# The q/k/v stage of a graph-attention and transformer kernel: the next stage's first steps in it, its transposes one entry later, and a weight split in pieces in the stage before

## The chip, the cores and the metric

One core of a Trainium2 chip runs the whole program. The time is device microseconds (us) of that core, from one launch; the program runs several stages one after another, with a barrier of all engines between them. The engines are PE (TensorE: matmuls; PEld are its weight loads), DVE (VectorE), ACT (ScalarE), POOL (GpSimd) and SP (SyncE, which here only issues DMAs). They have queues of their own and wait for each other on semaphores.

## What is computed

A graph attention over 4096 rows (2 x 2048, width 512) is followed by a transformer block with 16 heads of 32 columns. Of the block, only the head matters here:

```
h = layernorm(x, g1, be1);  h = h * (1.0 + scale_msa) + shift_msa
qkv = (h @ Wqkv + bqkv).reshape(B, L, 3, H, HD)
attn = softmax(einsum('blhd,bmhd->bhlm', q, k) * HD ** -0.5)      # B 2, H 16, L 2048, HD 32
out = einsum('bhlm,bmhd->blhd', attn, v).reshape(B, L, D) @ Wproj + bproj
```

Every softmax is taken with the row's maximum subtracted, so each row's maximum must be known before its first exponential.

## The kernel before

All is float32, with products of matmuls split: a number goes as a high part (rounded to the matmul's format) and a low part (the rest), and three passes of products are added.

**Stages.** Setup, graph (from about 129 us), q/k/v (from 476), attention (from 800.8), projection, MLP.

**graph_phase** runs over 32 tiles of 128 rows. Per tile POOL splits x (L589, L592), turns the mask to floats (L590, L594) and makes the mask's terms (L576 to L581); PE makes scores; DVE masks them, subtracts the maximum (L676 to L681) and divides (L689) around ACT's exponential (L619); PE transposes the weights (L744), ACT copies them (L623), and PE applies them. DVE's L657 makes the new rows, which SP stores; SP's loads of a later tile stand behind that store. On the side Wqkv is loaded in 4 chunks of 128 x 1536 and split: ACT makes the high part on tiles 8 to 11 (L629), POOL the low part on tiles 10 to 13 (L600). At tile 18 SP loads the first rows of the q/k/v stage into the memory in which the weight was staged.

**qkv_phase** runs over 8 chunks of 512 rows. Each chunk follows the list ORDER: 8 entries q (one 128 x 512 piece of q or k: 12 matmuls, L1000; ACT's L897 and L898 take it out, DVE's L937 makes the low part, SP stores it), 4 entries v (12 matmuls, DVE's L945, a store), and 4 entries h, which prepare the next chunk: 4 transposes on PE (L959), ACT's L878 and L879, DVE's L924. Ahead of its chunk's entries DVE normalises the next chunk (`norm`, ending with L914 at line 914), and the first h waits for that. PE, ACT and DVE go through the same list, each in its own queue.

When half of the rows (chunks 0 to 3, the first batch) are stored, SP loads the first two heads back in 12 DMAs of 256 KB (L848, L849; `heads_q`, `heads_k`), at the beginning of chunk 4. From then on, PE computes scores of the first 1024 rows of these two heads and DVE takes their maxima: 64 uses of 128 x 512 (L971, L920) in two PSUM banks, put behind entries of chunks 4 to 7, the first behind entry 10 (q5) of chunk 4.

**attention_phase** takes heads in pairs g, in two halves n of 1024 rows, each of 16 steps with 4 score tiles. PE makes the scores transposed (L1447), with the negated maxima as two more rows of q (high and low part) against two rows of ones in k, so that the maximum is subtracted in the matmul; ACT takes the exponential into one of 8 `prob` buffers (L1330); PE multiplies by v (L1415). Sums of the exponentials are built by POOL's adds (L1263) and, for some steps, by DMAs into `gathered` (the first plain, from SP; the next two adding, from POOL); PE finishes them (L1421). Beside this run PE's and DVE's maxima for later halves (L1400, L1345), 24 tiles (LEAD 6 x 4) ahead.

At its start the stage has 24 tiles of half 1 to do ahead, and the rows of half 0: DVE reduces the 64 maxima to 16 columns (`top_of(0)`), PE transposes them (L1406), DVE splits them (`parts(0)`), and SP writes them into q by 4 small DMAs (`rows(0)`, L1146), behind 8 large loads and ahead of 8 loads that the projection needs much later (Wproj, gates, biases, heads; L1187 to L1191). PE's first score waits for these rows and, on `cleared`, for POOL's memsets of ones (the row of ones of each of two k tiles, L1222).

Of the kernel before, what the change touches and what calls it, by code (L numbers as in the profile page):

```python
# [461 lines left out]
def graph_phase(nc, io, keep):  # L462

    with ExitStack() as ctx:
# [39 lines left out]
        w_loaded, w_hi, w_lo = m.sems("w_loaded", DC), m.sem("w_hi"), m.sem("w_lo")  # L504
        stage, W, x_rows = keep["q_stage"], keep["q_W"], keep["q_x"]
        first_x = m.sems("first_x", 2)
        W_LOAD, W_HIGH, W_LOW, X_LOAD = 3, 8, 10, 18
# [3 lines left out]
        def per_batch(eng, body):  # L511

            for t in range(NT):
                body(t, t % 2, t // NB, t % NB)

        @block.sync
        def _(sp):
# [19 lines left out]
            def body(t, s, b, tb):  # L537
# [13 lines left out]
                if t == X_LOAD:  # L551
                    sp.wait_ge(w_lo, DC)
# [12 lines left out]
        def _(pool):  # L565
# [17 lines left out]
            def body(t, s, b, tb):  # L583
# [21 lines left out]
        def _(act):  # L605
# [11 lines left out]
            def body(t, s, b, tb):  # L617
# [8 lines left out]
                if W_HIGH <= t < W_HIGH + DC:  # L626
                    c = t - W_HIGH
                    act.wait_ge(w_loaded[c], 16)
                    nc.scalar.activation(W[:, 0, c, :], stage[:, c, :], ACT.Identity).then_inc(w_hi, 1)  # L629
# [154 lines left out]
def qkv_phase(nc, io, keep):  # L784

    with ExitStack() as ctx:
# [25 lines left out]
        heads_loaded, m_done, m_read = m.sem("heads_loaded"), m.sem("m_done"), m.sem("m_read")  # L812
        block = m.block()
# [19 lines left out]
        def _(sp):  # L833
# [5 lines left out]
            def body(i, s):  # L839
# [10 lines left out]
                for kind, j in ORDER:  # L850
# [4 lines left out]
                    elif kind == "v":  # L855
                        sp.wait_ge(v_ready, i * 4 + j + 1)
                        sp.dma_start(io["v_d"][bass.ds(i * 512 + j * P, P), :], vs[j % 2]).then_inc(v_stored[j % 2], 16)
            for i in range(NCH):
                body(i, i % 2)
            for x in q_stored:  # L860
                sp.wait_ge(x, 16 * 2 * NCH)
            for x in v_stored:
                sp.wait_ge(x, 16 * 2 * NCH)

# [40 lines left out]
        def _(dve):  # L905
# [12 lines left out]
            def maximum(q):  # L918
                dve.wait_ge(m_done, q + 1)
                nc.vector.tensor_reduce(first_mx[:, q // 4, q % 4:q % 4 + 1], pM[q % 2][:], AX.X, ALU.max).then_inc(m_read, 1)  # L920
# [31 lines left out]
        def _(pe):  # L952
# [12 lines left out]
            def maximum(q):  # L965
                if q == 0:
                    pe.wait_ge(heads_loaded, 12 * 16)
                if q >= 2:
                    pe.wait_ge(m_read, q - 1)
                h, t, mc = q // 32, q // 4 % 8, q % 4  # L970
                nc.tensor.matmul(pM[q % 2][:], first_q[0:3 * HD, h, t * P:(t + 1) * P], first_k[0:3 * HD, h, mc * 512:(mc + 1) * 512],  # L971
# [36 lines left out]
def attention_phase(nc, io, keep):  # L1008

    with ExitStack() as ctx:  # L1010
# [7 lines left out]
        EARLY = 4  # L1018
# [59 lines left out]
        for q in range(EARLY):  # L1078
            fill((1, q))
        fill("turned 0")  # L1080
        for q in range(EARLY, LEAD * 4):
            fill((1, q))
# [22 lines left out]
        def exps(g, step):  # L1105
            return turns_of[g, step, 3] + 1

# [23 lines left out]
        def _(sp):  # L1131
# [53 lines left out]
            rows(0)  # L1185
# [6 lines left out]
            for n in range(2 * NG):  # L1192
# [9 lines left out]
                else:  # L1202
                    sp.wait_ge(cleared, 3 + U)
# [14 lines left out]
        def _(pool):  # L1218
            nc.gpsimd.memset(ones[:], 1.0).then_inc(cleared, 1)
            for k in range(U):  # L1220
                pool.wait_ge(cleared, 1 + k)
                nc.gpsimd.memset(raw(ks[k][KD:KD + 2]), 1.0).then_inc(cleared, 1)  # L1222
            for i, tile in enumerate((keep["p_heads_r"], keep["p_zt"])):
                pool.wait_ge(cleared, 1 + U + i)
                nc.gpsimd.memset(raw(tile), 0.0).then_inc(cleared, 1)
            pool.wait_ge(cleared, 3 + U)
# [878 lines left out]
```

## Time and profile before

| | us |
|---|---|
| median of 3 runs (3308.21 to 3312.79) | 3310.24 |
| the profiled run | 3309.95 |
| its span, from the first to the last instruction | 3308.2 |
| PE busy | 3173.0 (96%) |
| DVE busy | 1947.7 (59%) |
| POOL busy | 1620.3 (49%) |
| ACT busy | 1568.8 (47%) |
| mean granted clock of PE | 0.981 |

The rows that are read stand in a section of their own below. In a timeline a row has start, length, engine, line, operation, tile written <- tiles read, count, and in brackets how long the engine had been idle and who ended that. In a row of waits stand who waited <- for whom, the sum, the number and the longest. A matmul's own length is longer than its share of a series, as matmuls overlap. The granted clock is 1.00 for 2.4 GHz and 0.50 for 1.2 GHz.

### The profile page before, as it was taken

To read this page: it belongs to the slowest core of one execution; us is meant where nothing else is said; L and a number is where in the kernel's file an instruction comes from. 1 tells how busy PE (TensorE), PEld (TensorE's weight loads), DVE (VectorE), ACT (ScalarE), POOL (GpSimd) and SP (SyncE) were. 2 spreads that over 40 slices of the span, in tenths; PEclk is the share of its full clock that TensorE was granted. 3 is DMA by queue.
4 is the path that set the end of the run, shared out by engine and by line. 5 is a ranking of instruction groups with operands and counts; after the bars stand their busy time and mean duration, and the time that the engine had idled before them with its cause. 6 is when DMAs were issued, how large, how long until landed. Compare 5 with 4: busy or idle time off the path is not lost. (4 is left out here: it accounts for less than half of the span.)

```text
span 3308.2 us, 44377 instructions
## 1 busy us (share of the span) xinstructions
PE 3173.0 (96%) x16788; PEld 2165.2 (65%) x16788; DVE 1947.7 (59%) x3352; ACT 1568.8 (47%) x2879; POOL 1620.3 (49%) x800
## 2 busy tenths in 40 slices
PE   7899989998999999999999999999979799999998
PEld 5788877776555555555555555555438688888887
DVE  2477764465878778787787787787436322222221
ACT  0122224432666666666666666666645432222221
POOL 2366530000778778788788787787863000000000
PEclk9999989998999999999999999999989899999999
DMA  5143324635568767778667687667467421111100
GB/s 196 56 133 99 120 71 169 199 148 163 146 158 189 172 152 166 171 162 196 161 150 175 165 179 177 152 159 178 116 180 267 165 74 42 42 42 41 41 20 13
DMA packets 198866, 446.93 MB, mean 135 GB/s; under 512 B 65871, under 2 KB 87631, under 8 KB 167942
## 3 DMA queue, kind: packets, MB, share of 16 engines
q1 hardware_dynamic: 140006, 250.23, 22.3%
q0 software_dynamic: 18432, 134.23, 20.5%
q10 hardware_dynamic: 40224, 59.78, 7.7%
q8 instruction: 126, 2.06, 0.3%
q14 instruction: 78, 0.64, 0.1%
HBM read 157.39 MB, written 84.44 MB: 73 GB/s over the span
## 5 line engine op out<-in xcount | busy, mean ns | idle before, releaser
L1345 DVE TENSOR_REDUCE heads_mx<-att_pM 128x1 f32<-128x512 f32 x1984 | 1214.3, 679 | 325.2 <-PE att_pM L1400 324.2
L1330 ACT ACTIVATE att_prob<-att_pS 128x512 f32<-128x512 f32 x2048 | 1047.5, 618 | 360.9 <-PE att_pS L1447 354.4
L1263 POOL TENSOR_TENSOR att_acc<-att_acc,att_prob 128x2048 f32<-128x2048 f32 x224 | 1034.8, 4620 | 204.1 <-ACT att_prob L1330 193.6
L1415 PE MATMUL att_pO<-att_prob,att_V 128*32 128x512 f32 x4096 | 492.7, 598 | 0.0
L1447 PE MATMUL att_pS<-heads_q,heads_k 98*128 98x512 f32 x1024 | 424.2, 414 | 7.1 <-DMA heads_q<-att_nm 7.1
L1447 PE MATMUL att_pS<-att_qs,att_ks 98*128 98x512 f32 x1024 | 423.9, 418 | 2.4 <-ACT att_prob L1330 2.1
L1400 PE MATMUL att_pM<-att_ks,att_qs 96*128 96x512 f32 x1024 | 408.4, 399 | 0.0
L1400 PE MATMUL att_pM<-heads_k,heads_q 96*128 96x512 f32 x960 | 388.3, 409 | 3.4 <-PEq L107 3.4
L1985 PE MATMUL mlp_pu<-mlp_hs,mlp_W 128*128 128x512 f32 x1536 | 371.8, 391 | 12.4 <-POOL mlp_hs L1928 12.4
L1985 PEld LDWEIGHTS mlp_pu<-mlp_hs,mlp_W 128*128 128x128 f32 x1536 | 290.3, 189 | 73.4 <-POOL mlp_hs L1928 12.8
L1915 ACT ACTIVATE mlp_tu<-mlp_pu,keep_cols 128x512 f32<-128x512 f32 x128 | 88.3, 690 | 505.3 <-PE mlp_pu L1985 505.3
L1447 PEld LDWEIGHTS att_pS<-att_qs,att_ks 98*128 98x128 f32 x1024 | 192.0, 188 | 188.2 <-issue 98.5
L1447 PEld LDWEIGHTS att_pS<-heads_q,heads_k 98*128 98x128 f32 x1024 | 193.8, 189 | 180.0 <-issue 111.5
L1928 POOL TENSOR_TENSOR mlp_hs<-proj_early_bp,mlp_hs 128x512 fp32r<-128x512 f32 x16 | 20.7, 1296 | 534.3 <-ACT mlp_hs L1892 534.3
L1415 PEld LDWEIGHTS att_pO<-att_prob,att_V 128*32 128x32 f32 x4096 | 106.7, 109 | 241.6 <-ACT att_prob L1330 148.3
L1400 PEld LDWEIGHTS att_pM<-att_ks,att_qs 96*128 96x128 f32 x1024 | 194.6, 190 | 32.4 <-DVE heads_mx L1345 7.4
L1400 PEld LDWEIGHTS att_pM<-heads_k,heads_q 96*128 96x128 f32 x960 | 185.8, 194 | 41.4 <-DVE heads_mx L1345 13.1
L1942 DVE TENSOR_TENSOR proj_early_z_heads<-mlp_tu,proj_early_z_heads 128x512 fp32r<-128x512 f32 x64 | 45.4, 709 | 272.4 <-ACT proj_early_z_heads L1916 272.4
L1263 POOL TENSOR_TENSOR att_acc<-att_prob 128x2048 f32<-128x2048 f32 x32 | 146.9, 4590 | 114.6 <-ACT att_prob L1330 114.6
L1942 DVE TENSOR_TENSOR mlp_us<-mlp_tu,mlp_us 128x512 fp32r<-128x512 f32 x64 | 44.2, 691 | 265.0 <-ACT mlp_us L1916 265.0
L1000 PE MATMUL qkv_pq<-graph_LW,graph_W 128*128 128x512 f32 x768 | 185.0, 393 | 0.3 <-ACT graph_LW L879 0.3
L2004 PE MATMUL mlp_pa<-mlp_W,proj_early_z_heads 128*128 128x512 f32 x768 | 184.5, 389 | 0.0
(237 smaller groups left out, 3723.3 us busy)
## 6 DMA issues: line engine op xcount, KB each, us to landing
att_gathered<-att_prob POOLq DMA_DIRECT2D x128, 1024.0 KB, 8.2
att_gathered<-att_prob SPq DMA_DIRECT2D x64, 1024.0 KB, 6.2
qk_d<-graph_LW SPq DMA_DIRECT2D x64, 512.0 KB, 2.8
heads_q<-qk_d ACTq DMA_DIRECT2D x21, 512.0 KB
heads_k<-qk_d ACTq DMA_DIRECT2D x21, 512.0 KB
att_qs<-qk_d ACTq DMA_DIRECT2D x21, 512.0 KB, 7.1
att_ks<-qk_d ACTq DMA_DIRECT2D x21, 512.0 KB, 10.5
gat_xT<-in_xT SPq DMA_DIRECT2D x32, 256.0 KB, 3.3
```

The costliest lines, as they stand in the source:

```text
L1000: last = nc.tensor.matmul(out[:], a, r, start=n + c == 0, stop=n == 2 and c == DC - 1)
L1263: nc.gpsimd.tensor_tensor(acc[half][:], old[:], new[:], ALU.add).then_inc(added, 1)
L1330: nc.scalar.activation(prob[step % PR][:, c, :], pS[at % 3][:], ACT.Exp, scale=SCALE).then_inc(exp_done, 1)
L1345: nc.vector.tensor_reduce(mx[:, q // 4, q % 4:q % 4 + 1], bank(at)[:], AX.X, ALU.max).then_inc(m_read, 1)
L1400: nc.tensor.matmul(bank(at)[:], qs[k][0:KD, h, (half * 8 + t) * P:(half * 8 + t + 1) * P], ks[k][0:KD, h, mc * 512:(mc + 1) * 512], start= ...
L1415: last = nc.tensor.matmul(pO[c * HD:(c + 1) * HD, :], V[g % 2][:, mt, (c // 2) * HD:(c // 2 + 1) * HD], prob[step % PR][:, c, :], start=mt ...
L1447: nc.tensor.matmul(pS[at % 3][:], ks[k][:, h, mt * P:(mt + 1) * P], qs[k][:, h, (2 * half + c % 2) * 512:(2 * half + c % 2 + 1) * 512], st ...
L1915: nc.scalar.activation(tu[j % 2][:], pu[j % 4][:], ACT.Gelu, bias=bias)
L1928: nc.gpsimd.tensor_tensor(hs[s][:, 1, c, :], hf[c % 2][:], hs[s][:, 0, c, :], ALU.subtract).then_inc(h_lo, 1)
L1942: nc.vector.tensor_tensor(us[j % 2][:, 1, :], tu[j % 2][:], us[j % 2][:, 0, :], ALU.subtract).then_inc(u_lo, 1)
L1985: last = nc.tensor.matmul(pu[j % 4][:], W1[:, k, c, j * P:(j + 1) * P], hs[s][:, w, c, :], start=q + c == 0, stop=q == 2 and c == DC - 1)
L2004: last = nc.tensor.matmul(pa[nt][:], us[j % 2][:, k, nt * P:(nt + 1) * P], W2[:, w, j, :], start=j + q == 0, stop=j == MC - 1 and q == 2)
```

## The change

**In graph**, the weight is split in 12 pieces of 128 x 512 instead of 4 of 128 x 1536: ACT on tiles 6 to 17, POOL on tiles 8 to 19. The load of the first q/k/v rows moves from tile 18 to tile 22.

**In q/k/v**, the entries h stand later in ORDER, the first behind q0, q1, v0, q2, and the uses of the two banks go from 64 to 89: the 64 maxima of half 0, two of half 1, the transpose of the negated row maxima ("turn"), and 22 more of half 1. They are put behind all entries of chunks 5 to 7, and in chunk 4 from entry 5 (q3) on. DVE reduces the 64 maxima and splits their transpose; SP writes the rows in chunk 7; POOL sets the rows of ones of the first k tile.

**In attention**, all of that goes; the counts on semaphores follow. PE waits for v ahead of the first product with it rather than ahead of the first score.

```diff
-        W_LOAD, W_HIGH, W_LOW, X_LOAD = 3, 8, 10, 18
+        W_LOAD, W_HIGH, W_LOW, X_LOAD = 3, 6, 8, 22
+        def piece(n):
+            return n // 3, slice(n % 3 * D, (n % 3 + 1) * D)
...
-                if W_LOW <= t < W_LOW + DC:
-                    c = t - W_LOW
-                    pool.wait_ge(w_hi, c + 1)
-                    nc.gpsimd.tensor_tensor(W[:, 1, c, :], stage[:, c, :], W[:, 0, c, :], ALU.subtract).then_inc(w_lo, 1)
+                if W_LOW <= t < W_LOW + NPIECE:
+                    c, at = piece(t - W_LOW)
+                    pool.wait_ge(w_hi, t - W_LOW + 1)
+                    nc.gpsimd.tensor_tensor(W[:, 1, c, at], stage[:, c, at], W[:, 0, c, at], ALU.subtract).then_inc(w_lo, 1)
...
-        ORDER = [("q", 0), ("q", 1), ("h", 0), ("v", 0), ("q", 2), ("h", 1), ("q", 3), ("v", 1), ("h", 2), ("q", 4), ("q", 5),
-                 ("h", 3), ("v", 2), ("q", 6), ("q", 7), ("v", 3)]
-        NM = 64
+        ORDER = [("q", 0), ("q", 1), ("v", 0), ("q", 2), ("h", 0), ("q", 3), ("h", 1), ("v", 1), ("q", 4), ("h", 2), ("q", 5),
+                 ("v", 2), ("h", 3), ("q", 6), ("q", 7), ("v", 3)]
+        NM, AHEAD = 64, 24
+        USES = [(0, q) for q in range(NM)] + [(1, 0), (1, 1), "turn"] + [(1, q) for q in range(2, AHEAD)]
+        TURN = USES.index("turn")
-        SLOTS = [(i, e) for i in range(HEADS, NCH) for e in range(len(ORDER))
-                 if ORDER[e][0] != "h" and (e >= 3 if i > HEADS else e >= 10)]
+        SLOTS = [(i, e) for i in range(HEADS, NCH) for e in range(len(ORDER)) if ORDER[e][0] != "h" and (i > HEADS or e >= 5)]
...
+                    if TURN in maxima_behind(i, e):
+                        sp.wait_ge(m_read, TURN + 1)
+                        for w in range(2):
+                            for h in range(2):
+                                row = first_q[3 * HD + w:3 * HD + w + 1, h, 0:S // 2]
+                                sp.dma_start(raw(row).rearrange("a (t n) -> a t n", n=P), raw(nm[h * 8:(h + 1) * 8, w, :])).then_inc(top_rows, 16)
...
+            nc.gpsimd.memset(raw(first_k[3 * HD:3 * HD + 2]), 1.0).then_inc(ones_ready, 1)
...
             load_v(1)
-            rows(0)
...
-            for k in range(U):
-                pool.wait_ge(cleared, 1 + k)
+            for k in range(1, U):
+                pool.wait_ge(cleared, k)
                 nc.gpsimd.memset(raw(ks[k][KD:KD + 2]), 1.0).then_inc(cleared, 1)
...
-            for q in range(EARLY):
-                maxima(1, q)
-            top_of(0)
-            for q in range(EARLY, LEAD * 4):
-                maxima(1, q)
-            pe.wait_ge(cleared, 1 + U)
+            pe.wait_ge(cleared, U)
```

## Rows read from the trace of the kernel before

**Rows 1.** Busy time by stage: the q/k/v stage; then clock, DMA share, GB/s.

```profile
474.00:801.00 327.00, 299.13 (x1345) 242.61 (x1346) 171.73 (x345) 127.54 (x202) 0.14 (x2) 0.97 0.45 159
```

**Rows 2.** Timeline of attention's start: a memset and the first score.

```profile
800.98 3.51 POOL L1222 MEMSET heads_k<- 2x4096 f32 x1
822.21 0.77 PE L1447 MATMUL att_pS<-heads_q,heads_k 98*128 98x512 f32 x1 [7.09 <-DMA heads_q<-att_nm]
```

**Rows 3.** Waits of the q/k/v and graph stages: sum, times, longest.

```profile
PE qkv_pT L959 <- DVE graph_stage L914: 24.4, 8, 10.5
PEld qkv_pM L971 <- DVE heads_mx L920: 2.7, 11, 0.3
...
DVE gat_n L651 <- PE gat_p_n L704: 24.1, 18, 3.2
```

**Rows 4.** Timeline of ACT in graph: the copies of three tiles.

```profile
237.55 1.02 ACT L623 ACTIVATE gat_wT<-gat_p_wT 80x1024 f32<-80x1024 f32 x1 [5.45 <-PE gat_p_wT L744]
...
274.52 1.02 ACT L623 ACTIVATE gat_wT<-gat_p_wT 80x1024 f32<-80x1024 f32 x1 [3.70 <-PE gat_p_wT L744]
...
345.88 1.02 ACT L623 ACTIVATE gat_wT<-gat_p_wT 80x1024 f32<-80x1024 f32 x1 [4.05 <-PE gat_p_wT L744]
```

**Rows 5.** One line's instructions, ns min/median/max: the row DMAs at attention's start.

```profile
L1146 SPq DMA_DIRECT2D heads_q<-att_nm x4: 626/642/13080, 805.8 to 820.3; - x4
```

**Rows 6.** Timeline of attention's start: the last early load for the projection.

```profile
824.31 0.43 SPq L1191 DMA_DIRECT2D proj_early_heads<-in_heads  x1
```

**Rows 7.** DMA issues from attention's start, KB each, us to landing.

```profile
proj_early_heads<-in_heads SPq DMA_DIRECT2D x1, 64.0 KB, 5.6
...
att_gathered<-att_prob SPq DMA_DIRECT2D x1, 1024.0 KB, 4.7
```

**Rows 8.** Timeline of ACT and POOL in attention's first half.

```profile
849.80 4.09 ACT L1330 ACTIVATE att_prob<-att_pS 128x512 f32<-128x512 f32 x8 [1.77 <-PE att_pS L1447]
...
843.41 1.03 POOL L1236 DMA_DIRECT2D att_gathered<-att_prob  x1
...
862.41 14.11 POOL L1263 TENSOR_TENSOR att_acc<-att_acc,att_prob 128x2048 f32<-128x2048 f32 x3 [0.70 <-ACT att_prob L1330]
```

**Rows 9.** One tile's instructions, first and last start: the sums from POOL's adds.

```profile
L1421 PEld LDWEIGHTS att_pS<-att_acc,att_ones x256: 106/110/110, 886.4 to 2435.2; 128*32 128x32 f32 x128
```

**Rows 10.** The chain that ended last, start and length: twelve matmuls.

```profile
2608.54 2.72 PE mlp_pa L2004 x12
```

**Rows 11.** Timeline of chunk 2: q0 and q1, and the norm's end.

```profile
562.90 5.60 PE L1000 MATMUL qkv_pq<-graph_LW,graph_W 128*128 128x512 f32 x24
...
568.27 1.91 DVE L914 TENSOR_SCALAR graph_stage<-graph_stage,qkv_mv,qkv_rstd 128x512 f32<-128x512 f32 x4
```

**Rows 12.** Timeline of chunk 6: q0 and q1, DVE, the transposes, v0.

```profile
716.49 5.64 PE L1000 MATMUL qkv_pq<-graph_LW,graph_W 128*128 128x512 f32 x24
...
724.42 1.29 DVE L937 TENSOR_TENSOR graph_LW<-qkv_tq,graph_LW 128x512 fp32r<-128x512 f32 x2
...
724.57 0.66 PE L959 MATMUL qkv_pT<-keep_ident,graph_stage 128*128 128x128 f32 x4 [2.43 <-DVE graph_stage L914]
...
724.98 4.58 PE L1000 MATMUL qkv_pv<-graph_W,graph_LW 128*128 128x512 f32 x12
```

**Rows 13.** Timeline of chunk 4: q0 and q1, and the heads' last load.

```profile
635.90 5.60 PE L1000 MATMUL qkv_pq<-graph_LW,graph_W 128*128 128x512 f32 x24
...
643.58 0.42 SPq L849 DMA_DIRECT2D heads_k<-qk_d  x1
```

**Rows 14.** The same load alone: us from issue to landing.

```profile
DMA to landing us min/median/max: 15.3/15.3/15.3
```

**Rows 15.** PE by half microseconds: busy, granted clock, DMA share, GB/s.

```profile
827.50:828.00 0.50, 0.50 (x3) 0.75 1.12 369
```

**Rows 16.** Timeline of POOL in graph: one low part of the weight.

```profile
240.69 3.48 POOL L600 TENSOR_TENSOR graph_W<-graph_stage,graph_W 128x1536 fp32r<-128x1536 f32 x1
```

**Rows 17.** One line's instructions: DVE's subtraction of the maximum in graph.

```profile
L681 DVE TENSOR_TENSOR gat_aff<-gat_aff,gat_top x32: 824/824/3173, 138.4 to 463.3; 128x640 f32<-128x640 f32 x32
```

More of the change, by code:

```diff
@@ L625, in body @@
                     row_sum(t + 2)
-                if W_HIGH <= t < W_HIGH + DC:
-                    c = t - W_HIGH
+                if W_HIGH <= t < W_HIGH + NPIECE:
+                    c, at = piece(t - W_HIGH)
                     act.wait_ge(w_loaded[c], 16)
-                    nc.scalar.activation(W[:, 0, c, :], stage[:, c, :], ACT.Identity).then_inc(w_hi, 1)
+                    nc.scalar.activation(W[:, 0, c, at], stage[:, c, at], ACT.Identity).then_inc(w_hi, 1)
             per_batch(act, body)
@@ L916, in norm, with maximum @@
                 last.then_inc(xn_ready, 1)
-            def maximum(q):
-                dve.wait_ge(m_done, q + 1)
-                nc.vector.tensor_reduce(first_mx[:, q // 4, q % 4:q % 4 + 1], pM[q % 2][:], AX.X, ALU.max).then_inc(m_read, 1)
+            def maximum(at):
+                dve.wait_ge(m_done, at + 1)
+                if at == TURN:
+                    turned = pM[at % 2][0:S // P, 0:P]
+                    nc.vector.tensor_copy(nm[:, 0, :], turned).then_inc(nm_hi, 1)
+                    dve.wait_ge(nm_hi, 1)
+                    nc.vector.tensor_tensor(nm[:, 1, :], turned, nm[:, 0, :], ALU.subtract).then_inc(m_read, 1)
+                    return
+                half, q = USES[at]
+                if (half, q) == (1, 0):
+                    dve.wait_ge(top_ready, 1)
+                nc.vector.tensor_reduce(first_mx[:, q // 4, q % 4:q % 4 + 1], pM[at % 2][:], AX.X, ALU.max).then_inc(m_read, 1)
+                if at == NM - 1:
+                    dve.wait_ge(m_read, NM)
+                    nc.vector.tensor_reduce(top[:], first_mx[:], AX.X, ALU.max, negate=True).then_inc(top_ready, 1)
             def h_low(i, s, c):
@@ L963, in _, with maximum @@
                 transposes(0, c)
-            def maximum(q):
-                if q == 0:
+            def maximum(at):
+                if at == 0:
                     pe.wait_ge(heads_loaded, 12 * 16)
[L968 to L971, printed above, removed]
+                if at >= 2:
+                    pe.wait_ge(m_read, at - 1)
+                if at == TURN:
+                    pe.wait_ge(top_ready, 1)
+                    nc.tensor.transpose(pM[at % 2][0:S // P, 0:P], top[:], ident[:]).then_inc(m_done, 1)
+                    return
+                half, q = USES[at]
+                h, t, mc = q // 32, half * 8 + q // 4 % 8, q % 4
+                nc.tensor.matmul(pM[at % 2][:], first_q[0:3 * HD, h, t * P:(t + 1) * P], first_k[0:3 * HD, h, mc * 512:(mc + 1) * 512],
                                  start=True, stop=True).then_inc(m_done, 1)
@@ L1106, in exps, with rows_in @@
             return turns_of[g, step, 3] + 1
+        def rows_in(g, half):
+            return (g // U * 2 + half + 1) * 64 - (64 if g % U == 0 else 0)
         def turn(n):
@@ L1202, in _ @@
                 else:
-                    sp.wait_ge(cleared, 3 + U)
+                    sp.wait_ge(cleared, 2 + U)
                     sp.wait_ge(o_stored, 64 * (2 * NG - 2))
@@ L1411, in values @@
                 pe.wait_ge(exp_done, exps(g, step))
+                if step == 0:
+                    pe.wait_ge(v_loaded[g % 2], (g // 2 + 1) * 16)
                 if mt == 0 and g * 2 + half:
@@ L1450, in scores @@
                     maxima(*m_tile(g, step, c))
-            for q in range(EARLY):
-                maxima(1, q)
-            top_of(0)
-            for q in range(EARLY, LEAD * 4):
-                maxima(1, q)
-            pe.wait_ge(cleared, 1 + U)
+            pe.wait_ge(cleared, U)
             for g in range(NG):
-                pe.wait_ge(v_loaded[g % 2], (g // 2 + 1) * 16)
                 for step in range(ST):
```

42 lines of the change are left out of this document (22 added, 20 removed).

## The prediction, before the change was run

> **What bounds the kernel now.** I read the sums by stage first, then the waits, then the order of instructions wherever PE waits. PE is the engine to watch: in the q/k/v stage it is busy 299 of 327 us [rows 1], and the chain of waits ends in PE work. So the change can only gain where PE stands idle, and loses wherever it makes PE stand. Three such places matter. At attention's start the first score is issued at 822.21, behind a wait of 7.09 for the rows of the maxima, though the stage had begun by 801.0 with its memsets [rows 2]. In q/k/v PE waits for the normalised rows ahead of the transposes: 24.4 us in 8 waits, of which 10.5 once, at the very start [rows 3]. In graph three tiles are long: 274.52 - 237.55 = 36.97, against (345.88 - 274.52) / 7 = 10.19 each behind them, so 6.4 us too long [rows 4].
>
> **Attention's start.** The 24 maxima, the transpose and the four row DMAs leave; what then holds the first score is `cleared`, the memset of the second k tile. It is now the first long memset: 800.98 + 3.51 = 804.49 [rows 2], some 0.05 to the wait, so the first score at 804.55 instead of 822.21: **-17.65**. PE has been idle for 7 us by then, as it had before, so its slow start (below) is the same.
>
> What is late next is SP's queue. Its ninth DMA hung for 13.08 us from 805.8, to 818.9 [rows 5]. That was a row DMA; now it is the first of eight early loads for the projection, whose last was issued at 824.31 and landed 5.6 later, at 829.9 [rows 6, 7]. They move up by 2.1 (from 820.98, where the rows were through, to 818.9), to 827.8. Behind them SP sends the first `prob` tile to `gathered`: 1 MB, 4.7 us to landing [rows 7], so at 832.5. ACT needs it ahead of step 9, whose first exponential is the second of the eight at 849.80, at 850.3 [rows 8]; less 17.65 that is 832.65. So it just fits: I take **+0.5**, between 0 and 4.5 (rival 2). POOL waits for the same DMA ahead of its first accumulating send: 832.5 instead of 843.41 - 17.65 = 825.8, 6.7 late. Its last add of the half ended at 862.41 + 14.11 = 876.5 [rows 8], and PE used the sum at 886.4 [rows 9], 9.9 later: covered; without that cover it would cost up to 6.7.
>
> **The q/k/v stage, work.** Twelve matmuls of 512 columns take 2.72 us back to back [rows 10], so 24 more take 5.4, and with one small transpose **+5.5** on PE, which has no room for them. DVE's 24 maxima and the top lie beside, as DVE is busy 172 of 327 us [rows 1]. The row DMAs now stand on SP's queue in chunk 7, behind a wait for DVE's split; behind them wait a store of v and one of q, whose buffers are needed again only several entries later: nothing. POOL's memset of 3.51 lies where POOL has nothing else. There are two banks for the maxima, and PE waited for DVE there 11 times, 2.7 in all [rows 3]; now two per entry are the rule: **+0.6** (0 to 3).
>
> **Transposes one entry later.** They stand behind q0, q1, v0, q2 instead of behind q0, q1. In chunk 2 q0 began at 562.90 and the normalised rows were done at 568.27 + 1.91 = 570.18 [rows 11], 7.3 later; PE now comes to the transposes at 4 x 2.72 = 10.9. So all seven waits go: 24.4 - 10.5 = **-13.9**. The one in chunk 6, 2.43 long, had also cost clock: the 12 matmuls of v0 behind it took 4.58 [rows 12] where 2.72 and the last one's own 0.2 were due: another **-1.6**.
>
> **First maxima too early.** They moved from behind q5 to behind q3 of chunk 4. There q0 began at 635.90 [rows 13], so PE comes to the first maximum after five groups and one set of transposes (0.5): 635.90 + 13.6 + 0.5 = 650.0. It waits for all 12 loads of the heads; the last was issued at 643.58 and landed 15.3 later, at 658.9 [rows 13, 14]. Nothing that the change moves stands ahead of these loads on SP. So PE, and all q/k/v groups behind it, stands for **8.9** us. After a wait that long PE comes back at half its clock: from the first score at 822.21 it took until 827.6 before the granted clock rose from 0.5 (0.75 as the mean of 827.5 to 828.0) [rows 15]. That is 5.4 us at 1.2 instead of 2.4 GHz, half of it lost: **+2.7**.
>
> **Maxima behind q0 and q1 of chunks 5 and 6.** Before, the first stood behind v0. DVE first normalises the next chunk. In chunk 6 PE began q0 at 716.49, and DVE came out of the norm to q0's low part at 724.42, two of these in 1.29, 0.65 each [rows 12]. A maximum costs the same, so DVE has read the first bank at 725.75. PE has done q0, two maxima and q1 at 716.49 + 2.72 + 0.46 + 2.72 = 722.4 and needs that bank for its third maximum: it waits 3.4, and 0.3 at the fourth. That is 3.7, more than the 2.43 behind which the clock fell, so 1.6 for the clock again: 5.3 for each of the two chunks, **+10.6**. Chunk 7 has no norm.
>
> q/k/v in sum: 5.5 + 0.6 - 13.9 - 1.6 + 8.9 + 2.7 + 10.6 = **+12.8**.
>
> **Graph's weight split.** ACT's and POOL's four instructions become twelve of a third, on tiles 6 to 17 and 8 to 19. POOL's piece takes 3.48 / 3 = 1.2 [rows 16], and ends about where POOL waits for the next mask anyway. So the 6.4 should go. What can take from it is DVE: its subtraction of the maximum takes 0.82 but once took 3.17 [rows 17], 2.35 more, as long as a POOL instruction of that size lasts. A piece could hold it for up to 1.2 in each of 12 tiles; behind it DVE waited for PE in 18 tiles, 24.1 in all, 1.3 each [rows 3], which covers most. I take 0.9 off: **-5.5** (-6.4 to +8).
>
> The Trainium skill, SBUF — State Buffer, section Who interferes with whom, speaks against the pieces: a VectorE instruction with two SBUF inputs and a GpSimd instruction that reads SBUF exclude each other for the whole instruction. The trace's one long subtraction agrees with it; by that rule alone, each piece in its full length on the path, rival 3 would follow.
>
> **Sum.** -17.65 + 0.5 + 12.8 - 5.5 = -9.85. The profiled run took 3309.95 (span 3308.2), 0.3 under the median of 3310.24, so 3300.1 against the profiled run and 3300.4 against the median: I say 3300.
>
> **Rivals.** 1: the heads arrive in time. If their loads are done by 650, the 8.9 and 2.7 go: 3300 - 11.6 = 3288. For it: nothing but that the loads share the queues with stores that could come later. Against it: the last load landed at 658.9, and the loads are issued at the same place. Chance 0.08.
>
> 2: the two sends to `gathered` are now issued back to back and land together, at 827.8 + 2 x 4.7 = 837.2, 4.5 behind step 9's need; ACT and then PE wait. 3300 + 4 = 3304. For it: both are ready long before SP comes to them. Against: alone they landed one by one, and a queue gives the first one's bytes first. Chance 0.15.
>
> 3, slower: each of the 12 pieces holds DVE's subtraction for its whole 1.2 us, and the tile's chain of DVE, ACT and PE has no room for it: 12 x 1.2 = 14.4, against the 6.4 saved +8.0 in graph instead of -5.5. 3300 + 13.5 = 3313.5, and with a piece that lasts 1.5 beside other traffic 3317. For it: the one subtraction of 3.17, and that PE waits for DVE's product in most tiles. Against: DVE then stands 1.3 before its next instruction. It decides against the change from 9.85 - 5.5 + x = 0 on, that is where graph as a whole loses 4.4 us, 0.9 a tile. Chance 0.10.
>
> **How the numbers follow.** The forecast, 3300 with 3294 to 3306 from its own terms (0.5 to 4.5 at attention's start, 1.6 more or less for each clock fall, 0 to 3 for the banks), has 0.67. A difference under 0.2%, 6.6 us, is about what a measurement of this kernel cannot tell from none; that puts the edge at 3303.6. Faster: 0.58 of the forecast, rival 1 with 0.08, 0.02 of rival 2: 0.68. Same: 0.08 of the forecast, 0.12 of rival 2, 0.02 of rival 3: 0.22. Slower: 0.08 of rival 3, 0.01 of rival 2, 0.01 of the forecast's tail: 0.10. The range is 3291 to 3309: it leaves out rival 1 (0.08), most of rival 3 (0.08) and the forecast's tails.
>
> **What the profile of the changed kernel would show.** Right: the first score 3.7 to 3.8 us behind the stage's first memset; no wait of the transposes for the norm but at the stage's start; one wait of about 9 us on PE ahead of the first maximum, with 5 us at clock 0.5 behind it; waits of 3 to 4 us on PE ahead of the third maximum of chunks 5 and 6; graph's tiles 10 to 13 at 10 to 10.5 us. Wrong: if PE does not wait for the heads (rival 1), if ACT's exponentials of step 9 wait for `gathered` for more than 1 us (rival 2), or if DVE's subtraction is over 1.5 in most tiles from 8 to 19 (rival 3). If the norm's waits merely move to the next instruction in chunks 0 to 4, I lose up to 9.

## The result, and the profile after

The changed kernel takes 3298.79 us (median of 5 runs, 3295.42 to 3300.58); the kernel before took 3310.24 (5 runs, 3308.21 to 3313.09). The ratio is 0.9965, with an interval of 0.9952 to 0.9978. In a later comparison it is 0.9974 (0.9963 to 0.9984). So the change gains 0.35% in the one and 0.26% in the other, and the forecast was 3300. The profiled run took 3298.79, with a span of 3296.7, 11.5 under that of before.

The question is whether the sum came out by its own terms. Cut at the same events in both timelines (the first transposes of q/k/v, attention's first memset, the copy of the sums that ends attention's first half), the 11.5 us lie so:

| part | before | after | difference | forecast |
|---|---|---|---|---|
| setup and graph, to 483.42 and 476.88 | 483.42 | 476.88 | -6.54 | -5.5 |
| q/k/v, to 800.80 and 808.16 | 317.38 | 331.28 | +13.90 | +12.8 |
| attention's start, to 887.91 and 877.92 | 87.11 | 69.76 | -17.35 | -17.15 |
| all that follows | 2420.29 | 2418.78 | -1.51 | 0 |

The last line is within what varies from run to run: in the thirteen profiled runs of this study that stretch took 2415 to 2424 us, whatever the kernel.

First the waits of PE in the q/k/v stage, after: who waited for whom, the sum, the number, the longest.

```profile
PE qkv_pT L992 <- DVE graph_stage L935: 10.9, 1, 10.9
PE qkv_pM L1009 <- DMA heads_k<-qk_d: 8.9, 1, 8.9
PE qkv_pM L1009 <- DVE heads_mx L950: 6.3, 2, 3.2
```

Against [rows 3], seven of the eight waits for the norm are gone, and two new kinds stand there: one of 8.9 for the heads' loads, and two for DVE's maxima, 6.3 together. Both were in the forecast (8.9, and 3.7 twice).

Next the timeline of PE in that stage, after: each chunk's first group, and what is disturbed.

```profile
476.88 1.97 PE L992 MATMUL qkv_pT<-keep_ident,graph_stage 128*128 128x128 f32 x8 [10.93 <-DVE graph_stage L935]
...
483.54 6.76 PE L1038 MATMUL qkv_pq<-graph_LW,graph_W 128*128 128x512 f32 x21 [0.28 <-ACT graph_LW L900]
...
519.24 5.60 PE L1038 MATMUL qkv_pq<-graph_LW,graph_W 128*128 128x512 f32 x24
...
622.84 5.60 PE L1038 MATMUL qkv_pq<-graph_LW,graph_W 128*128 128x512 f32 x24
...
645.94 1.22 PE L1009 MATMUL qkv_pM<-heads_k,heads_q 96*128 96x512 f32 x2 [8.87 <-DMA heads_k<-qk_d]
...
647.67 4.55 PE L1038 MATMUL qkv_pv<-graph_W,graph_LW 128*128 128x512 f32 x12
...
672.89 2.90 PE L1038 MATMUL qkv_pq<-graph_LW,graph_W 128*128 128x512 f32 x12
...
682.15 1.39 PE L1009 MATMUL qkv_pM<-heads_k,heads_q 96*128 96x512 f32 x2 [3.14 <-DVE heads_mx L950]
683.34 5.32 PE L1038 MATMUL qkv_pv<-graph_W,graph_LW 128*128 128x512 f32 x12
...
719.90 2.90 PE L1038 MATMUL qkv_pq<-graph_LW,graph_W 128*128 128x512 f32 x12
...
729.16 1.39 PE L1009 MATMUL qkv_pM<-heads_k,heads_q 96*128 96x512 f32 x2 [3.15 <-DVE heads_mx L950]
730.35 4.12 PE L1038 MATMUL qkv_pv<-graph_W,graph_LW 128*128 128x512 f32 x12
...
765.62 2.91 PE L1038 MATMUL qkv_pq<-graph_LW,graph_W 128*128 128x512 f32 x12
```

The same of before, as far as it isn't in [rows 11 to 13]:

```profile
483.42 1.97 PE L959 MATMUL qkv_pT<-keep_ident,graph_stage 128*128 128x128 f32 x8 [10.53 <-DVE graph_stage L914]
...
490.09 5.06 PE L1000 MATMUL qkv_pq<-graph_LW,graph_W 128*128 128x512 f32 x21 [0.28 <-ACT graph_LW L879]
...
526.38 5.60 PE L1000 MATMUL qkv_pq<-graph_LW,graph_W 128*128 128x512 f32 x24
...
674.66 5.63 PE L1000 MATMUL qkv_pq<-graph_LW,graph_W 128*128 128x512 f32 x24
...
759.67 5.63 PE L1000 MATMUL qkv_pq<-graph_LW,graph_W 128*128 128x512 f32 x24
```

Behind the three waits after, PE ran at half clock. The granted clock fell to 0.50 (1.2 GHz) about 640.7 and 681.7, while PE stood, and came back at 651.0 and 688.5; in chunk 6 it was at 0.50 from 729.5 to 732.9. By half microseconds, after (busy, count, granted clock, DMA share, GB/s):

```profile
650.50:651.00 0.50, 0.50 (x3) 0.50 0.07 25
...
688.50:689.00 0.50, 0.50 (x4) 0.95 0.00 0
```

From one first group to the next, the two timelines make a ledger by chunk. The forecast's terms stand beside it; the 5.5 of PE's work go by the uses that each chunk gained (7, 6, 6 and 6), and the 0.6 for the banks belongs to no chunk.

| chunk | before | after | difference | forecast |
|---|---|---|---|---|
| 0 | 42.96 | 42.36 | -0.60 | -2.1 (norm) |
| 1 to 3 | 109.52 | 103.60 | -5.92 | -5.2 (norm) |
| 4 | 38.76 | 50.05 | +11.29 | -1.7 + 8.9 + 2.7 + 1.5 = +11.4 |
| 5 | 41.83 | 47.01 | +5.18 | -2.4 + 5.3 + 1.3 = +4.2 |
| 6 | 43.18 | 45.72 | +2.54 | -2.4 - 1.6 + 5.3 + 1.3 = +2.6 |
| 7, to the memset | 41.13 | 42.54 | +1.41 | +1.3 |

Attention's start, after, by the timeline: the memset, the first score, SP's loads that hang, its two sends, ACT's eight exponentials of which the second begins step 9, and the copy of the first sums.

```profile
808.35 3.51 POOL L1257 MEMSET att_ks<- 2x4096 f32 x1
811.91 0.79 PE L1477 MATMUL att_pS<-heads_q,heads_k 98*128 98x512 f32 x1 [5.83 <-POOL att_ks L1257]
...
813.32 15.77 SPq L1222 DMA_DIRECT2D proj_early_stage<-in_Wproj  x4
...
831.03 2.05 SPq L1200 DMA_DIRECT2D att_gathered<-att_prob  x2
...
839.87 4.09 ACT L1365 ACTIVATE att_prob<-att_pS 128x512 f32<-128x512 f32 x8 [1.77 <-PE att_pS L1477]
...
877.92 0.60 ACT L1339 ACTIVATE att_zs<-att_pS 128x512 f32<-128x512 f32 x1 [4.72 <-PE att_pS L1451]
```

The two sends alone, after: their issue, and the time to their landing.

```profile
L1200 SPq DMA_DIRECT2D att_gathered<-att_prob x2: 596/1001/1406, 831.0 to 832.5; - x2
DMA to landing us min/median/max: 9.1/9.6/10.1
```

The first score stands 3.56 behind the memset's start ([rows 2] gave 21.23). The sends landed 9.1 and 10.1 after issue, so the first at 840.1 and the second at 842.6, and step 9 began at 840.4. (A first landing at 841.1 would have held step 9, which shows no wait.) The forecast's landing, 832.5, is 839.9 in this timeline (7.36 later by the first memsets), and its "just fits" was literally so: nothing waits, and nothing is to spare.

Graph, after: the copies that stood at 237.55, 251.63 and 274.52 before ([rows 4] has the first and the third), then two around the load of the first q/k/v rows.

```profile
238.08 1.02 ACT L628 ACTIVATE gat_wT<-gat_p_wT 80x1024 f32<-80x1024 f32 x1 [5.34 <-PE gat_p_wT L749]
248.54 1.03 ACT L628 ACTIVATE gat_wT<-gat_p_wT 80x1024 f32<-80x1024 f32 x1 [5.49 <-PE gat_p_wT L749]
...
268.74 1.02 ACT L628 ACTIVATE gat_wT<-gat_p_wT 80x1024 f32<-80x1024 f32 x1 [5.36 <-PE gat_p_wT L749]
...
381.72 1.02 ACT L628 ACTIVATE gat_wT<-gat_p_wT 80x1024 f32<-80x1024 f32 x1 [4.05 <-PE gat_p_wT L749]
396.14 1.02 ACT L628 ACTIVATE gat_wT<-gat_p_wT 80x1024 f32<-80x1024 f32 x1 [3.65 <-PE gat_p_wT L749]
```

The three tiles take 30.66 instead of 36.97: 6.3 gained. In all twelve profiled runs with the pieces they took 30.2 to 31.1. The one tile behind the load of the first rows takes 14.42, two tiles after that load, wherever it stands; to move it from tile 18 to 22 gained nothing.

### The profile page after: what moved, and what is told of

Read it like the earlier page. It is cut to its first block and busy times, and to the rows that moved or that the text cites. A ratio compares the mean times of both kernels' runs of the same rounds, so it can differ in the third digit from the quotient of the medians.

```text
span 3296.7 us, 44393 instructions
## 1 busy us (share of the span) xinstructions
PE 3167.4 (96%) x16788; PEld 2161.6 (66%) x16788; DVE 1948.7 (59%) x3352; ACT 1569.3 (48%) x2887; POOL 1621.4 (49%) x808
## 5 line engine op out<-in xcount | busy, mean ns | idle before, releaser
L1380 DVE TENSOR_REDUCE heads_mx<-att_pM 128x1 f32<-128x512 f32 x1960 | 1200.9, 680 | 323.7 <-PE att_pM L1428 322.7
L1428 PE MATMUL att_pM<-heads_k,heads_q 96*128 96x512 f32 x936 | 374.5, 400 | 0.0
L2010 PEld LDWEIGHTS mlp_pu<-mlp_hs,mlp_W 128*128 128x128 f32 x1536 | 289.4, 188 | 73.0 <-POOL mlp_hs L1953 12.8
L1428 PEld LDWEIGHTS att_pM<-heads_k,heads_q 96*128 96x128 f32 x936 | 179.1, 191 | 31.5 <-DVE heads_mx L1380 7.0
```

Of the source, the lines that this page charges most:

```text
L1380: nc.vector.tensor_reduce(mx[:, q // 4, q % 4:q % 4 + 1], bank(at)[:], AX.X, ALU.max).then_inc(m_read, 1)
L1428: nc.tensor.matmul(bank(at)[:], qs[k][0:KD, h, (half * 8 + t) * P:(half * 8 + t + 1) * P], ks[k][0:KD, h, mc * 512:(mc + 1) * 512], start= ...
L2010: last = nc.tensor.matmul(pu[j % 4][:], W1[:, k, c, j * P:(j + 1) * P], hs[s][:, w, c, :], start=q + c == 0, stop=q == 2 and c == DC - 1)
```

## The experiments

Theory: four places make the sum, each with the price above, and the parts of the change pay separately: graph and the later transposes gain, and the moved maxima cost more in q/k/v than they save in attention. Rivals: the pieces hold DVE; the norm's waits only move; the moved maxima are what pays; and, at attention's start, the backlog on SP's queue binds. Each median is of 4 to 11 executions, and ratios are to the kernel before on the same chip.

| run | median us | before | ratio, interval |
|---|---|---|---|
| pieces_only | 3303.25 | 3307.24 | 0.9984 (0.9975 to 0.9993) |
| order_and_pieces | 3293.43 | 3307.24 | 0.9957 (0.9944 to 0.9970) |
| norm_in_two_parts | 3294.18 | 3307.24 | 0.9952 (0.9939 to 0.9964) |
| heads_in_two_halves | 3289.14 | 3307.24 | 0.9942 (0.9925 to 0.9959) |
| memset_not_awaited | 3299.83 | 3308.67 | 0.9973 (0.9964 to 0.9982) |
| memset_and_loads | 3299.62 | 3308.67 | 0.9968 (0.9956 to 0.9980) |
| qkv_three_edits | 3284.52 | 3308.67 | 0.9929 (0.9916 to 0.9943) |
| all_edits | 3278.68 | 3308.67 | 0.9911 (0.9898 to 0.9925) |
| changed_again | 3299.00 | 3307.60 | 0.9974 (0.9963 to 0.9984) |
| order_and_pieces_again | 3290.24 | 3307.60 | 0.9948 (0.9935 to 0.9962) |
| all_paced | 3273.32 | 3307.60 | 0.9894 (0.9879 to 0.9909) |

**pieces_only.** The kernel before with the new split in `graph_phase`.

```diff
-        W_LOAD, W_HIGH, W_LOW, X_LOAD = 3, 8, 10, 18
+        W_LOAD, W_HIGH, W_LOW, X_LOAD = 3, 6, 8, 22
...
-                    nc.gpsimd.tensor_tensor(W[:, 1, c, :], stage[:, c, :], W[:, 0, c, :], ALU.subtract).then_inc(w_lo, 1)
+                    nc.gpsimd.tensor_tensor(W[:, 1, c, at], stage[:, c, at], W[:, 0, c, at], ALU.subtract).then_inc(w_lo, 1)
```

> The kernel before with the weight split in 12 pieces in graph, and nothing else of the change. Mine: the three long tiles lose their 6.5 us (251.63 - 237.55 = 14.08 and so on become some 10.3 each), and nothing takes it back later, since a barrier of all engines stands between graph and q/k/v: 3310.2 - 6.5 = 3303.7. Rival (the pieces hold DVE's subtraction, 1.2 in each of 12 tiles): 3310 to 3318, with the subtraction at over 1.5 us in most tiles from 8 to 19.

From graph's first copy to the first transposes it took 333.7 instead of 339.6, 5.9 less; the ratio is 5.3 us of 3307.24 (2.3 to 8.3), and the medians are 4.0 apart. The gain of graph stands by itself, and the rival of DVE being held has no room in it: the subtraction took 1.63 in one tile and 1.29 or less in all others, where the rival asked for over 1.5 in most.

**order_and_pieces**, and later **order_and_pieces_again**, on one chip with **changed_again** (the changed kernel as it is).

```diff
-        ORDER = [("q", 0), ("q", 1), ("h", 0), ("v", 0), ("q", 2), ("h", 1), ("q", 3), ("v", 1), ("h", 2), ("q", 4), ("q", 5),
-                 ("h", 3), ("v", 2), ("q", 6), ("q", 7), ("v", 3)]
+        ORDER = [("q", 0), ("q", 1), ("v", 0), ("q", 2), ("h", 0), ("q", 3), ("h", 1), ("v", 1), ("q", 4), ("h", 2), ("q", 5),
+                 ("v", 2), ("h", 3), ("q", 6), ("q", 7), ("v", 3)]
...
-                 if ORDER[e][0] != "h" and (e >= 3 if i > HEADS else e >= 10)]
+                 if ORDER[e][0] != "h" and (e >= 2 if i > HEADS else e >= 10)]
```

> The kernel before with two parts of the change, the 12 pieces and the later transposes; the maxima stay where they were (64 uses, the first behind q5 of chunk 4, none behind q0 and q1), and attention keeps its first steps. Mine: -6.5 for graph and -15.5 for the seven waits and the clock behind one of them: 3310.2 - 22 = 3288, with no wait of the transposes for the norm in chunks 0 to 6. That is less than the whole change takes (3298.8), so that moving the maxima, as it was done, costs about 11: it saves 17.7 at attention's start and loses 11.3 to the wait for the heads, 11.1 to the waits in chunks 5 and 6 and 6 in work. Rival (the moved maxima are what pays, and the waits for the norm merely move to the next instruction): 3300 or more, slower than the whole change.

> The kernel before with the 12 pieces and the later transposes alone, again, beside the changed kernel on the same chip. What lies between the two is the move of the maxima. Mine: by the profiled runs it adds 25.0 to q/k/v (306.2 against 331.3) and takes 17.7 from attention (first memset to the first half's sums 87.5 against 69.8), so the changed kernel is the slower of the two by 7: 3291 to 3293 against 3298. Rival (the move pays for itself): not under the changed kernel's time.

> The changed kernel itself, on the same chip as the next two, so that they can be compared. Mine: 3296 to 3301. From the profiled runs so far, what does not belong to the change varies from run to run: the half before the last of attention took 47.7, 49.4 or 51.0 us, and the projection 150 or 153, in kernels of every kind. No rival.

The part of the change without the moved maxima is faster than the whole: 3290.24 against 3299.00 on one chip, with intervals that don't overlap. q/k/v took 306.2 (305.7 the second time) against the changed kernel's 331.3, and attention's start 87.5 (88.4) against 69.8. So the moved maxima cost 25 and saved 18. The rival, that they pay, is out. Its size was 3288 in the forecast and is 3293 and 3290, as the later transposes gave 11.1 and not 15.5. What is missing is above all in chunk 4 (42.94 and 40.51, where before took 38.76), here by ACT's and PE's timeline in the first of the two runs:

```profile
648.84 0.69 ACT L902 ACTIVATE qkv_tq<-qkv_pq,keep_cols 128x512 f32<-128x512 f32 x1 [7.57 <-DMA qk_d<-graph_LW]
...
653.98 0.79 PE L976 MATMUL qkv_pM<-heads_k,heads_q 96*128 96x512 f32 x1 [3.06 <-DVE heads_mx L925]
```

ACT waits for a store of q that stands on SP's queue behind the next rows and the heads' 12 loads, 4 MB, and DVE and PE wait behind ACT. The kernel before had that wait too, but only 3.2 us of it. The changed kernel doesn't show it, since there PE stands 8.87 for the loads themselves.

**norm_in_two_parts.** In chunks 5 and 6 of the changed kernel DVE does q0's entry between the statistics and the rest of the norm.

```diff
+    if between:
+        between()
     dve.wait_ge(root_ready, n + 1)
...
+                if split_norm(i):
+                    norm(i + 1, 1 - s, lambda: entry(0, *ORDER[0]))
```

> The changed kernel, but in chunks 5 and 6 DVE does entry q0 (its low part and its two maxima) between the statistics of the norm and its end, and ACT does q0 ahead of the norm's square root. Nothing is left out. Mine: PE's third maximum of these chunks finds its bank read, as the norm alone had held DVE: the two waits of 3.14 and 3.15 go, and with them the half clock behind them (683.34 + 5.32 and 730.35 + 4.12 for twelve matmuls that take 2.9): 6.1 + 5.0 = 11.1, so 3298.8 - 11 = 3288. The norm ends 2 us later, at 9.9 behind q0's start, and the transposes come at 10.9 or later: no wait there. Rival (DVE has too much to do in these chunks, whatever the order): the wait moves to the transposes or to the next maxima, 3 us or more in each chunk, and the time stays within 4 of 3298.8.

It is 3294.18, 0.9952. q/k/v took 322.9, 8.4 under the changed kernel. By chunk, 7.6 of this lie in chunks 5 and 6 (42.53 and 42.57 instead of 47.01 and 45.72) and 1.7 in the clock of chunk 0, which the edit doesn't touch and which differs from run to run (below); chunk 4 took 0.8 more. The place in chunk 6, by PE's timeline:

```profile
722.27 1.10 PE L1023 MATMUL qkv_pM<-heads_k,heads_q 96*128 96x512 f32 x2
723.20 2.90 PE L1052 MATMUL qkv_pv<-graph_W,graph_LW 128*128 128x512 f32 x12
726.90 1.09 PE L1023 MATMUL qkv_pM<-heads_k,heads_q 96*128 96x512 f32 x2 [0.80 <-DVE heads_mx L958]
```

The 3.15 and the half clock are gone. Some 0.8 comes back one maximum later, and the two pairs of maxima take 1.1 each instead of 0.6: DVE is still late, by some 1.7 a chunk. So what held PE was in the main the order of DVE's work, and for the rest its amount; of the 11 forecast, 7.6 came.

**heads_in_two_halves.** The first head's six loads have a semaphore of their own.

```diff
-                if at == 0:
-                    pe.wait_ge(heads_loaded, 12 * 16)
+                if at in (0, NM // 2):
+                    pe.wait_ge(heads_loaded[at // (NM // 2)], 6 * 16)
```

> The changed kernel, but the 12 loads of the first two heads count on two semaphores, and PE waits for the first head's six ahead of the first maximum and for the second head's six ahead of the 33rd. Nothing is left out. Mine: the loads land one after the other, as their bytes go through (6.8 us after issue for the first, 15.4 for the last), so the sixth lands about half way, some 638 to 640 where PE came at 637.07: the wait of 8.87 falls to 1 to 3 us, and with a short wait the clock stays: 3298.8 - 8.4 = 3290. Rival (the loads share the engines and land all at about the same time, or what PE waited for was not the loads): the wait stays over 6 and the time within 3 of 3298.8.

It is 3289.14, 0.9942 (forecast 3290); q/k/v took 320.1, 11.2 less than in the changed kernel. By PE's timeline:

```profile
638.76 0.73 PE L1009 MATMUL qkv_pM<-heads_k,heads_q 96*128 96x512 f32 x2 [1.92 <-DMA heads_k<-qk_d]
...
639.69 4.59 PE L1038 MATMUL qkv_pv<-graph_W,graph_LW 128*128 128x512 f32 x12
```

The wait is 1.92 where it was 8.87: it was the loads, and they land in order. The clock fell all the same (4.59 for twelve matmuls), against the expectation. Chunk 4 took 7.8 less (42.30 instead of 50.05). The rest of the 11.2 lies in the clock of chunks 0, 5 and 6, which differs from run to run (last section).

**memset_not_awaited.** PE waits for the second k tile's ones only ahead of the pair that uses them.

```diff
-            pe.wait_ge(cleared, U)
...
+                    if g == 1 and step == 0:
+                        pe.wait_ge(cleared, U)
```

> The changed kernel, but PE waits for the memset of the second k tile only ahead of the second pair's scores, not ahead of the first score. Nothing is left out. This tests what stands next behind attention's start. Mine: the first score comes 3.6 us earlier, and after 2.2 us of idle instead of 5.8, so PE may keep its clock (another 3.0): all is 3.6 to 6.6 earlier. But the sends to gathered, which hang behind the early loads of the projection on SP's queue, landed at 840.1 and 842.6 in the changed kernel, where ACT's exponential of step 9 began at 840.4 with nothing to spare; that need moves up to 834 to 837, the landing doesn't. So ACT and then PE wait there for 3.3 to 6.3 us, and half the clock behind it takes 0 to 2.5 more: against 3298.8 it gives -0.3 to +2, that is 3298 to 3301. Rival (the backlog on SP's queue is no limit): 3292 to 3295, with no wait of ACT at step 9.

It is 3299.83, 0.9973: no gain. The first score came at once (808.32), and then, by ACT's timeline:

```profile
840.65 3.12 ACT L1365 ACTIVATE att_prob<-att_pS 128x512 f32<-128x512 f32 x6 [3.67 <-DMA att_gathered<-att_prob]
```

The 3.7 gained are lost at step 9, to the very landing that the changed kernel had only just met, and PE's granted clock falls behind it (0.50 from 842.2 to 845.6). From the first memset to the first sums it took 71.4, where the changed kernel took 69.8.

**memset_and_loads.** As the run above, and the eight early loads behind the two sends.

```diff
-            for c in range(DC):
-                sp.dma_start(keep["p_stage"][:, c, :], io["Wproj"][c * P:(c + 1) * P, :]).then_inc(weights_early, 16)
...
                 send_first(n)
+                if n == 0:
+                    for c in range(DC):
+                        sp.dma_start(keep["p_stage"][:, c, :], io["Wproj"][c * P:(c + 1) * P, :]).then_inc(weights_early, 16)
```

> As the run before (the memset not awaited), and the eight early loads of the projection stand behind the first half's two plain sends to gathered on SP's queue, not ahead of them. Nothing is left out. Mine: the sends go out as soon as the exponentials of steps 1 and 3 are done and land by about 825 and 831, ahead of the need at 834; nothing waits at step 9, and the gain stays: 3298.8 - 6.6 = 3292 (3295 if the clock falls all the same). Rival (what held step 9 is not the place on the queue but the traffic): the same time as the run before, 3298 to 3301.

The wait at step 9 is gone, and the first sums come 66.2 behind the memset, 3.6 less than in the changed kernel: the place on the queue was what held it. The other 3.0 don't come, as the clock falls although PE stands only 2.13 between the stages (0.50 from 811.0 to 817.7). By time it stays unclear: 3299.62, and an interval that covers the changed kernel's.

**qkv_three_edits.** The two q/k/v edits, with the next rows' load behind the heads'.

```diff
-                if before(i, NCH - 2):
-                    sp.wait_ge(xn_ready, i + 1)
-                    load(i + 2, s)
                 if i == HEADS:
...
+                if before(i, NCH - 2):
+                    sp.wait_ge(xn_ready, i + 1)
+                    load(i + 2, s)
```

> The changed kernel with DVE's norm in two parts around entry q0 in chunks 5 and 6, the heads' loads on two semaphores, and the load of the next rows (1 MB) behind the heads' 12 loads on SP's queue instead of ahead of them. Nothing is left out. By the profiled runs of the two edits alone, the q/k/v stage took 8.4 and 11.2 less (of the 11.2 some 1 in its first chunk's clock); the 1 MB, some 4 us at the rate there, should take away the wait of 1.92 that is left and the half clock behind it (1.7). Mine: -8.4 - 10.2 - 3.6 = -22, so 3276.6, with the q/k/v stage at 309 to 311 from its first transpose to attention's first memset. Rival (in chunk 4 the normalised rows or the rows of chunk 6 come late because of the later load, or DVE becomes the limit): -15 or less, 3284 or more, with a wait of the transposes for the norm in chunk 4 or 5.

It is 3284.52, 0.9929, with q/k/v at 313.0: 18.3 gained and not 22, and 1.6 of the 18.3 is chunk 0's clock. The heads' wait is gone and the one for the store is back, by ACT's and PE's timeline:

```profile
647.41 0.69 ACT L926 ACTIVATE qkv_tq<-qkv_pq,keep_cols 128x512 f32<-128x512 f32 x1 [7.28 <-DMA qk_d<-graph_LW]
...
650.05 1.09 PE L1023 MATMUL qkv_pM<-heads_k,heads_q 96*128 96x512 f32 x2 [2.04 <-DVE heads_mx L958]
```

The time lies in the range of the rival, without its sign: no transpose waited for the norm in chunks 4 and 5. The rival looked for the loss at the norm; it stood at the stores.

**all_edits.** All of these, and the first rows in 8 pieces on tiles 22 to 29.

```diff
+                if X_LOAD <= t < X_LOAD + 8:
+                    k, n = divmod(t - X_LOAD, 4)
+                    sp.dma_start(x_rows[k][:, n, :], io["x1_d"][(t - X_LOAD) * P:(t - X_LOAD + 1) * P, :]).then_inc(first_x[k], 16)
```

> The three q/k/v edits, the memset not awaited, the early loads behind the two sends, and, in graph, the first rows of q/k/v loaded in 8 pieces of 256 KB on tiles 22 to 29 instead of 2 of 1 MB on tile 22. Nothing is left out. In every run so far, of before and after alike, the tile two behind that load took 14.3 to 14.4 us instead of 10.2: the next mask stands behind 2 MB on SP's queue. Mine: the terms add up, as barriers of all engines part the stages: -22 in q/k/v, -6.6 at attention's start, -4.1 in graph: 3298.8 - 32.7 = 3266, about 1.3% under before. Rival (one of the gains is taken back in another place, above all the pieces each delaying a mask by 1 us): 3272 or more, with tiles 24 to 31 of graph at 11 or more each.

It is 3278.68, 0.9911, and not 3266. By parts, against the changed kernel's profile: q/k/v -16.5 instead of -22 (the wait for the store again, here with half a clock: 4.42 for twelve matmuls), attention's start -3.0 instead of -6.6, setup and graph -1.2 instead of -4.1, and +0.5 in all that follows. Within graph the edit does what was forecast: the long tile takes 10.36 instead of 14.42, and the last 13 tiles 127.9 instead of 132.4, so the mask had stood behind 2 MB on SP's queue. The rest is lost in setup and earlier tiles, which the edit doesn't touch: from its first copy to the first transposes graph took 330.7 here, and between 332.1 and 336.7 in the ten runs that have the pieces and load the first rows on tile 22 alone. Again the time is in the rival's range without its sign (no tile behind the load's pieces took 11 or more).

**all_paced.** SP's loads in chunk 4 spread between its stores.

```diff
+                    load_head(0)
...
+                    if i == HEADS and e == 3:
+                        load_next()
+                    if i == HEADS and e == 8:
+                        load_head(1)
```

> The kernel of all edits, with SP's loads in chunk 4 spread out: only the first head's six ahead of the chunk's stores, the next rows (1 MB) behind the store of q2, the second head's six behind that of q4. Nothing is left out. In the two kernels with three q/k/v edits PE waited 2.0 to 2.2 in chunk 4 for DVE, which waited for ACT, which waited 7.3 to 7.4 for the landing of a q store that stood behind 4 MB of loads; in one of them half a clock followed (4.42 for twelve matmuls). Mine: that wait goes, 2.1 and up to 1.6: 2 to 4 under the kernel of all edits (0.9911 of before), so 0.990 of before, some 3276, q/k/v at 309 to 311. Rival (the loads, being spread, delay other stores, or the second head comes late for the 33rd maximum): the time stays at 0.991 or more, with a new wait of 2 us or more in chunks 4 or 5.

It is 3273.32, 0.9894, faster than both kernels. q/k/v took 312.0 where 309 to 311 were expected; chunk 4 took 38.60, and 42.90 in the kernel of all edits. The waits of PE in the stage:

```profile
PE qkv_pT L1016 <- DVE graph_stage L953: 10.9, 1, 10.9
...
PE qkv_pM L1033 <- DVE heads_mx L968: 2.5, 3, 0.9
```

No wait for a load or behind a store is left in chunk 4. With the moved maxima's waits out of the way, the move pays: q/k/v and attention's start take 378.7 together, where order_and_pieces took 393.7, some 5 of it for the store and the clock behind it. (Some 3 of the gain are the edits of attention's start; a kernel with the loads so spread and the maxima unmoved was not run.)

## Why the forecast was right, and where not

**The start of attention.** Forecast -17.65 + 0.5, measured -17.35. The memset does hold the first score, and the sends to `gathered` just arrive. That this is an edge is shown by memset_not_awaited, where 3.7 us less ahead of it are lost there. Rival 2 (both sends late by 4.5) is out: they landed at 840.1 and 842.6, one after the other. That the landing came out to 0.2 us is luck, as two steps to it missed and cancel: the last early load landed 29.7 behind the stage's first memset (830.55 + 7.3) and not 27.0, and the first send 2.2 behind that load and not 4.7.

**The heads' loads.** Forecast 8.9 and 2.7 for the clock; measured 8.87, and from 645.94 to 652.06 the two maxima, the transposes and v1 took 6.1 where 3.7 are due at full clock: 2.4. Rival 1 is out.

**Chunks 5 and 6.** Forecast 3.7 and 1.6 each; measured 3.14 and 3.15 of wait. Behind the waits the half clock cost some 3.1 and 1.9, so together 6.2 and 5.1: 11.3 where 10.6 were forecast. norm_in_two_parts shows that the place of DVE's norm is the cause. The waits were 0.6 shorter than forecast and the clock dearer, so the two misses cancel. The 1.6 was read from one row, chunk 6's wait of 2.43 [rows 12]; in the same trace chunk 5 waited 2.42, at no loss behind it:

```profile
682.71 0.66 PE L959 MATMUL qkv_pT<-keep_ident,graph_stage 128*128 128x128 f32 x4 [2.42 <-DVE graph_stage L914]
683.12 2.99 PE L1000 MATMUL qkv_pv<-graph_W,graph_LW 128*128 128x512 f32 x12
```

The +0.6 for the banks rests on a row of PEld [rows 3], whose waits overlap PE's work; PE itself waited for no bank before, and after, beside the two waits above, only 0.89 at the stage's end.

**The norm's waits.** The step "so all seven waits go" holds for the waits but not for its whole price. In chunk 0 the 2.07 gave 0.60: behind the first transposes the 21 matmuls of q0 and q1 took 6.76 instead of 5.06, since the clock rose later. That is chance: the two runs of order_and_pieces, which are one kernel, took 5.06 and 6.88 there. In chunks 1 to 3 it gave 1.97 each, 0.23 more than the wait.

**Graph.** Forecast -5.5, measured -6.5, of which 6.3 in the three tiles. The step that failed is "I take 0.9 off" for DVE being held. It is held, but at no cost: DVE's and POOL's timeline, after, in one tile:

```profile
240.32 1.28 POOL L605 TENSOR_TENSOR graph_W<-graph_stage,graph_W 128x512 fp32r<-128x512 f32 x1 [1.94 <-ACT graph_W L634]
...
241.04 1.24 DVE L686 TENSOR_TENSOR gat_aff<-gat_aff,gat_top 128x640 f32<-128x640 f32 x1
```

The subtraction takes 1.23 or 1.24 instead of 0.82 in seven of the twelve tiles, where the piece begins 0.7 ahead of it and has some 0.6 left to run; the rule of the Trainium skill (SBUF — State Buffer, Who interferes with whom: such a pair excludes each other) agrees with that. Its longest is shorter than in [rows 17]:

```profile
L686 DVE TENSOR_TENSOR gat_aff<-gat_aff,gat_top x32: 824/826/1236, 138.9 to 458.0; 128x640 f32<-128x640 f32 x32
```

The six tiles from 238.08 to 299.27 still take 10.2 each, as those without a piece did in [rows 4]. So rival 3's lock is real, and at 0.4 a tile its price on the path is none that shows.

**What the forecast did not see** is that the wait for the heads covered another: a store of q behind 4 MB on the same queue. It cost nothing in the change, and 2.0 to 3.1 us of wait in four profiled runs (three kernels) in which PE didn't wait for the heads; all_paced, where it is taken away, is the fastest.

## What to carry to other kernels

A sum over several moves can come out small because its terms are large and cancel: cut the span at the barriers, make one run of the parts that should gain, and the part that loses is found (here the whole was slower than two of its parts together). Work moved into a busy stage must be placed against three things there: when its data have landed, what the engine that frees its banks is doing just then, and what stands behind its loads on their queue. Behind each wait that is taken away, look for the one that it covered, and take that price into the sum.

## What the runs showed of the chip that was not expected

The price of the clock after a wait is not fixed by the wait. The two runs of order_and_pieces have the same wait in the same place, 3.06 and 3.02; behind it the twelve matmuls took 5.23 in one and 3.01 in the other:

```profile
655.28 5.23 PE L1005 MATMUL qkv_pq<-graph_LW,graph_W 128*128 128x512 f32 x12
...
654.39 0.50 PE L976 MATMUL qkv_pM<-heads_k,heads_q 96*128 96x512 f32 x1 [3.02 <-DVE heads_mx L925]
...
655.09 3.01 PE L1005 MATMUL qkv_pq<-graph_LW,graph_W 128*128 128x512 f32 x12
```

In heads_in_two_halves the waits of 3.12 and 3.13 in chunks 5 and 6 were followed by 3.94 and by 2.90:

```profile
674.16 1.39 PE L1009 MATMUL qkv_pM<-heads_k,heads_q 96*128 96x512 f32 x2 [3.12 <-DVE heads_mx L950]
675.35 3.94 PE L1038 MATMUL qkv_pv<-graph_W,graph_LW 128*128 128x512 f32 x12
...
719.72 1.10 PE L1009 MATMUL qkv_pM<-heads_k,heads_q 96*128 96x512 f32 x2 [3.13 <-DVE heads_mx L950]
720.66 2.90 PE L1038 MATMUL qkv_pv<-graph_W,graph_LW 128*128 128x512 f32 x12
```

The Trainium skill (TensorE: Matmul & The Clock Gate, Part 1: The HAM clock gate) says that the number of slow matmuls varies between runs of one kernel; the two runs of order_and_pieces agree, here in the middle of a stage. So in these runs a wait of 2 to 3 us cost itself and, behind it, between nothing and some 3 us.
